# A graph kernel's front end: two blocks in float32 made one block in half-float parts, table stored in 49 blocks of 1 MB

## The chip, the cores and the metric

One core of a Trainium2 chip runs the whole program as one launch. The metric is the device time of one execution in microseconds (us), the median of a few executions. The engines are TensorE (PE; PEld is its weight load), VectorE (DVE), ScalarE (ACT), GpSimd (POOL) and SyncE (SP), which here only issues DMAs. Each engine runs its own instruction list in order; they meet at semaphores, and at the barrier that ends every block of the program.

## What is computed

Four graph layers over 6250 nodes with 64 features and 206250 edges, with layer norms between them. The first is a relational layer, and only its first step is touched here:

```python
# N=6250 nodes, D=64 features, R=32 relations, E=206250 edges sorted by dst
gathered = x[src]                                   # [E, D]
seg = dst * R + edge_type
per_node_rel = segment_sum(gathered, seg, N * R).reshape(N, R, D)
x = layernorm(x + einsum('nri,rio->no', per_node_rel, weight))   # weight [32, 64, 64]
# then: three GCN layers and a linear layer, layernorm;
#       an edge MLP with a GRU update, layernorm;
#       one more GCN layer, layernorm
```

The kernel computes the relational layer as a table and a lookup: `rel_table[n*R + r] = x[n] @ weight[r]` for every node and relation, and then, for each edge, the row `src*R + edge_type` is fetched and added at `dst`.

## The kernel before

Nodes are padded to 49 blocks of 128 (`NB`), edges stand in 1612 tiles of 128 (`ET`). `build` (L1417 on) runs the stages one after another; each is a block of its own with a barrier at its end.

- `load` (L208) brings src, dst, rel (806 KB each) and all weights and biases in with 21 DMAs on SP's queue. ACT and DVE wait for all of them (semaphore `loaded`), then DVE makes `src_rel`, the row number of each edge, and `local`, dst less the first destination of its tile. That first destination is spread to all partitions by four float32 matmuls (L252). DVE also scales the weights of later layers (`bounds`, `ww`).
- `relation_table` (L316) loads the relation weights `w0` (64 partitions x 2048) and `xT` (64 partitions x 6272), and for each of the 49 blocks of nodes multiplies: four matmuls of 512 columns (L354), float32, contraction over 64 partitions. They fill four of the eight banks of PSUM. DVE copies the left 1024 columns out and ACT the right 1024 (L364) into `y`, a ring of two whole blocks, and SP stores the block, 1 MB, in one DMA (L466). Copies of block b wait for the store of block b-2, matmuls of block b for the copies of block b-2.
- Between its copies DVE does a search: for 25 groups of 128 node pairs it counts over 1612 tile starts (`count_tiles`, L395), POOL then fetches 8 finer starts for each pair (L374, 25 gathers), DVE picks one (`find_grains`), POOL fetches 1 KB of edges for each pair (L379, 25 gathers), and DVE splits these (`split_rows`, L423 to L434).
- `first_pass` (L481) follows behind the barrier. POOL issues 1612 gathers from `rel_table` (L576), PE sums rows by destination (L600), and on the side the graph's counts are built (L591, L542). The later layers read the counts, not the table.
- The rest (`layer_norm`, `graph_layers`, `edge_mlp_sum`, `gru`) takes its turn after that. `graph_layers` reads one flag, `fast`, which `first_pass` computes from `wides` and the counts. Where it is set, a layer is a dense product with the counts.

Of the kernel before, what the change touches and what calls it, by code (L numbers as in the profile page):

```python
# [42 lines left out]
FAR = 8192  # L43
PER = BANK // P
# [38 lines left out]
def alloc(nc, ctx):  # L83
# [58 lines left out]
    m.firsts_passed = free_h[:, PG * P // 2:PG * P // 2 + ET // 2].bitcast(BF16)  # L142
    m.pair_hi = m.acc[:, R * D:R * D + PG * P].bitcast(I32).rearrange("p (g e) -> p g e", g=PG)
    m.firsts = m.rows.rearrange("p b d -> p (b d)")[:, 2 * R * D:2 * R * D + ET]
# [40 lines left out]

    m.always = edge_semaphores(sem, "", RING0)
# [15 lines left out]
    m.norm_step, m.norm_stored, m.norm_steps = sem("norm_step"), sem("norm_stored"), 0  # L202
# [5 lines left out]
def load(nc, m, a):  # L208

    with nc.semaphore("loaded") as loaded, nc.semaphore("iotas") as iotas, nc.semaphore("ready") as ready, \  # L210
            nc.semaphore("based") as based, nc.semaphore("ident_zero") as ident_zero, \
            nc.semaphore("sized") as sized, nc.semaphore("bounded") as bounded, nc.Block() as block:
        row_bias = [(m.bout, "bout"), (m.bh, "bh"), (m.b2, "b2"), (m.b3, "b3"),
                    (m.wc, "wc")]
        plain = [(m.src, "src"), (m.dst, "dst"), (m.rel, "rel"),
                 (m.w1, "w1"), (m.ww[0:D, 0:3, :], "w1"), (m.ww[D:P, 0:3, :], "w1"), (m.ww[0:D, 3, :], "w3"),
                 (m.ww[D:P, 3, :], "w3"), (m.wout, "wout"), (m.wab, "wab"), (m.w2, "w2"), (m.w3, "w3")]
        bhh = m.cur[:, 0:3, :].rearrange("p b d -> p (b d)")
# [4 lines left out]
        total = 16 * (len(row_bias) + len(plain) + len(of_gru) + 1)  # L223

        @block.sync
        def _(sp):
            for t, name in plain:
                sp.dma_start(t if isinstance(t, bass.AP) else t[:], a[name]).then_inc(loaded, 16)
# [87 lines left out]
def relation_table(nc, m, weights, xT, table, grain_firsts, grain_rows):  # L316
# [4 lines left out]
    with ExitStack() as ctx:  # L321
# [36 lines left out]
        def copy(e, b, copied, lo):  # L358
            e.wait_ge(multiplied, b + 1)
            if b >= 2:  # L360
                e.wait_ge(stored[b % 2], 16 * (b // 2))
# [1141 lines left out]
```

## Time and profile before

| what | us |
|---|---|
| median of 3 executions | 5366.65 (5365.69 to 5373.88) |
| profiled execution: its own time | 5366.68 |
| profiled execution: span | 5364.9 |
| `load`, to the barrier | 0 to 31.6 |
| wait for `w0` and `xT` | 31.6 to 44.1 |
| 49 blocks of the table, to the barrier | 44.1 to 384.6 |
| `first_pass` | 384.6 to about 2404 |
| the rest | about 2404 to 5364.9 |

Share of the span: PE 75% busy, DVE 58%, POOL 58%, ACT 43%. Such shares are means over stages with different limits, so the table is to be read by stage: what the front is worth is the distance from 0 to 384.6 us.

### The profile page before, as it was taken

Reading aid. Unit: us, or ns where it says so; the run is one execution under the profiler, and the core shown is the slowest. Engines: PE = TensorE matmul, PEld = TensorE weight load, DVE = VectorE, ACT = ScalarE, POOL = GpSimd, SP = SyncE. Lnnn points to the kernel's source line nnn. Section 1 sums busy time; section 2 is a strip of 40 time slices with the busy share of each in tenths; the row PEclk is TensorE's granted clock in tenths of the full one; section 3 lists DMA queues with packets and bytes.
Section 4 is the critical chain, followed back from the end, with each engine's and each line's share of the span. In section 5 each row is a group of like instructions: output and inputs, shape, how many; then the busy total and the mean of one; then the engine's idle time right before and its main releaser. Section 6 shows DMA issues by size and latency. Waiting matters only on the chain. (4 is left out here: it accounts for less than half of the span.)

```text
span 5364.9 us, 108843 instructions
## 1 busy us (share of the span) xinstructions
PE 4035.5 (75%) x21969; PEld 2743.9 (51%) x21969; DVE 3085.6 (58%) x8679; ACT 2305.4 (43%) x6137; POOL 3110.4 (58%) x3284
## 2 busy tenths in 40 slices
PE   7986666666666666667998588888888887888747
PEld 2333333333333333334555576677667766767723
DVE  3347777777777777763112555666666665565551
ACT  1126666666666666651100244444444444444320
POOL 0127777777777777760000377777777777777500
PEclk9995555555555555557998799999999999999978
DMA  3341121112111211125763333333333333333234
GB/s 135 158 161 45 44 50 44 44 44 50 44 44 44 50 44 44 44 62 210 279 271 127 93 105 104 104 105 105 104 105 105 104 104 105 104 105 104 70 141 166
DMA packets 403202, 533.05 MB, mean 99 GB/s; under 512 B 90860, under 2 KB 312460, under 8 KB 396716
## 3 DMA queue, kind: packets, MB, share of 16 engines
q1 hardware_dynamic: 297948, 369.90, 19.8%
q0 software_dynamic: 105168, 162.05, 13.6%
q8 instruction: 48, 0.79, 0.1%
q14 instruction: 38, 0.31, 0.0%
HBM read 432.81 MB, written 98.81 MB: 99 GB/s over the span
## 5 line engine op out<-in xcount | busy, mean ns | idle before, releaser
L1100 POOL DMA_INDIRECT store<-p_table,store x1612 | 1539.9, 955 | 1118.7 <-ACT store L1059 628.1
L576 POOL DMA_INDIRECT store<-rel_table,store x1612 | 1521.4, 944 | 572.8 <-issue 490.8
L600 PE MATMUL ps<-store 128*65 128x128 f32 x3224 | 1071.5, 441 | 540.6 <-DMA store<-rel_table,store 308.3
L1131 PE MATMUL ps<-arena,ident 128*128 128x128 f32 x3224 | 781.3, 326 | 372.6 <-DVE arena L1171 344.0
L600 PEld LDWEIGHTS ps<-store 128*65 128x65 f32 x3224 | 488.6, 212 | 944.4 <-DVE arena L650 671.3
L1072 ACT ACTIVATE arena<-ps 128x128 f32<-128x128 f32 x1612 | 447.6, 278 | 1112.8 <-PE ps L1134 1013.8
L1180 DVE TENSOR_TENSOR arena<-arena,ps 128x128 f32 x1612 | 464.3, 288 | 663.6 <-PE ps L1141 352.9
L1131 PEld LDWEIGHTS ps<-arena,ident 128*128 128x128 f32 x3224 | 525.0, 204 | 597.6 <-DVE arena L1171 558.1
L542 ACT CAST arena<-ps 128x392 fp8e4<-128x392 f32 x784 | 801.6, 1022 | 0.0
L650 DVE TENSOR_TENSOR arena<-arena,ps 65x128 f32 x1612 | 451.9, 280 | 538.0 <-PE ps L600 461.2
L540 ACT ACTIVATE arena<-ps,less 128x392 bf16<-128x392 f32 x784 | 460.4, 587 | 622.4 <-PE ps L591 609.2
L1134 PE MATMUL ps<-arena 128*128 128x128 f32 x3224 | 667.1, 291 | 0.0
L1141 PE MATMUL ps<-store,arena 128*128 128x128 f32 x3224 | 666.7, 291 | 0.2 <-ACT arena L1072 0.2
L1171 DVE SCALAR_TENSOR_TENSOR arena<-wc,attr,store 128x128 f32<-128x128 f32 x1612 | 560.0, 347 | 145.8 <-DMA store<-p_table,store 123.5
L769 PE MATMUL ps<-arena,store 128*128 128x512 fp8e4 (+1 forms) x2548 | 537.1, 369 | 108.0 <-DMA arena<-counts 108.0
L631 DVE TENSOR_TENSOR los<-ps,rel 128x512 bf16<-128x512 f32 x784 | 533.2, 680 | 0.0
L1141 PEld LDWEIGHTS ps<-store,arena 128*128 128x128 f32 x3224 | 532.8, 208 | 0.4 <-issue 0.4
L1134 PEld LDWEIGHTS ps<-arena 128*128 128x128 f32 x3224 | 531.7, 207 | 0.0
L591 PE MATMUL ps<-keys,los 128*128 128x98 bf16 x3136 | 407.7, 281 | 141.5 <-DVE keys L634 138.9
L1125 PE MATMUL ps<-ident,store 128*128 128x128 f32 x1612 | 467.0, 290 | 34.7 <-DVE store L1163 32.2
L1163 DVE TENSOR_SCALAR store<-iota,local 128x128 f32<-128x128 f32 x1612 | 481.6, 300 | 0.0
L1066 ACT COPY arena<-ps 128x128 f32<-128x128 f32 x1612 | 429.4, 266 | 75.2 <-PE ps L1125 67.7
(158 smaller groups left out, 3173.6 us busy)
## 6 DMA issues: line engine op xcount, KB each, us to landing
arena<-counts SPq DMA_DIRECT2D x196, 784.0 KB, 7.3
arena<-q_table SPq DMA_DIRECT2D x1612, 64.0 KB
rel_table<-arena SPq DMA_DIRECT2D x49, 1024.0 KB, 3.8
counts<-arena SPq DMA_DIRECT2D x49, 784.0 KB, 3.4
store<-rel_table,store POOLq DMA_INDIRECT x1612, 2.5
store<-p_table,store POOLq DMA_INDIRECT x1612, 2.5
p_table<-arena SPq DMA_DIRECT2D x1, 3136.0 KB, 12.6
q_table<-arena SPq DMA_DIRECT2D x1, 3136.0 KB, 14.2
```

Source lines behind the costliest of these rows:

```text
L542: act.copy(m.block_counts[:, k, :, v * WIN:(v + 1) * WIN].rearrange("p h (q n) -> p q h n", n=PAIR), sums.rearrange("p (q h n) -> p q h n" ...
L576: pool.indirect_dma_start(feat[:, u, 0:D], None, table, bass.IndirectOffsetOnAxis(ap=stage[:, u:u + 1], axis=0)).then_inc(landed[u], 16)
L600: nc.tensor.matmul(m.ps[0:D + 1, u % 3, 0:P], feat[:, u, :], onehot[:, u, :], start=True, stop=True).then_inc(summed, 1)
L631: dve.tensor_tensor(m.los[:, v % 2, :, :], lo_iota.unsqueeze(1).broadcast_to([P, SLOTS, P]), m.pair_lo[:, bass.ds(w * SLOTS, SLOTS)].unsqu ...
L769: add = nc.tensor.matmul(m.ps[:, k % 4, 0:n * P], m.parts[:, l % 2, b, :], m.ring[:, slot(k), 0:n, b * P:(b + 1) * P], start=b == 0, stop= ...
L1100: pool.indirect_dma_start(m.feat[:, u, :], None, table, bass.IndirectOffsetOnAxis(ap=m.stage[:, u:u + 1], axis=0)).then_inc(landed[u], 16)
L1125: nc.tensor.transpose(m.ps[:, 2 + u % 2, 0:P], m.onehot[:, u % RING, :], m.ident[:]).then_inc(spread, 1)
L1131: nc.tensor.matmul(m.ps[:, 4 + u % 2, 0:HID], m.ident[:], act_in[:, u % 2, :], start=True, stop=False)
L1134: nc.tensor.matmul(m.ps[:, 4 + u % 2, 0:HID], turned_hot[:, u % 2, :], window_q[:, u % HALF, :], start=False, stop=True).then_inc(hidden, 1)
L1141: nc.tensor.matmul(m.ps[:, u % 2, 0:P], act_out[:, u % 2, :], m.onehot[:, u, :], start=True, stop=True).then_inc(summed, 1)
L1163: dve.tensor_scalar(m.onehot[:, u, :], m.iota[:], m.local[:, bass.ds(i * RING + u, 1)], None, ALU.is_equal).then_inc(compared, 1)
L1171: dve.scalar_tensor_tensor(act_in[:, u % 2, :], m.wc[:], m.attr[:, bass.ds(g, 1)], m.feat[:, u % RING, :], op0=ALU.mult, op1=ALU.add).then ...
```

## The change

`load` and `relation_table` become one function, `front`, without a barrier between them.

- **Half-float parts.** `w0` and `xT` are loaded twice each, into partitions 0 to 63 and 64 to 127. ACT scales them by numbers made from their sums of squares and rounds to float16. DVE computes the remainder of `w0` (all 128 partitions) and that of `xT` (the lower 64 partitions). One float32 matmul of 64 rows becomes two float16 matmuls of 128 rows into the same bank. The copies out of PSUM multiply by `unscale`.
- **Units.** The 49 blocks are cut in 98 units of 1024 columns; four units fit in PSUM. ACT copies two of three units, DVE the third. `y` is a ring of six units, three blocks, and SP still stores whole blocks of 1 MB. The copy of unit u waits for the store of block u//2-3.
- **Search.** The count over 1612 tile starts becomes one over 202 starts of 64 grains, done at the beginning; POOL fetches 64 starts in place of 8. `x` is also loaded by rows, for its sum of squares.
- **Loads.** The order on SP's queue is: starts, `w0` twice, `x`, `xT` twice, edges, tile starts (spread by the DMA), then the 20 small ones. ACT takes the absolute values of `w1` and `b1` after waiting for all of them, ahead of its first copy.
- **Semaphores** of the later stages are shared and count on from where they stand.

```diff
-            for b in range(NB):
-                for q in range(4):
-                    k = nc.tensor.matmul(m.ps[:, 4 * (b % 2) + q, :], m.xT[:, b * P:(b + 1) * P],
-                                         w0[:, q * BANK:(q + 1) * BANK], start=True, stop=True)
...
+            pe.wait_ge(w_low, 1)
+            for u in range(units):
+                b, h = u // 2, u % 2
+                pe.wait_ge(x_low, piece_of(b) + 1)
+                if u >= 4:
+                    pe.wait_ge(act_copied if by_act[u - 4] else dve_copied, copies_before(u - 4) + 1)
...
+                for q in range(2):
+                    for k in range(2):
+                        last = nc.tensor.matmul(m.ps[:, 2 * (u % 4) + q, :], x_parts[:, b * P:(b + 1) * P],
+                                                w_parts[:, k, h * half + q * BANK:h * half + (q + 1) * BANK],
+                                                start=k == 0, stop=k == 1)
...
+            act.wait_ge(w_landed, 32)
+            act.activation(w_parts[:, 1, :], wf, ACT.Square, accum_out=squares[:, 0:1]).then_inc(squared, 1)
+            act.wait_ge(x_landed, 16)
+            act.activation(x_parts[:, 0:NB * D], x_rows, ACT.Square, accum_out=squares[:, 1:2]).then_inc(squared, 1)
...
+            act.wait_ge(xT_landed, 32)
+            high(0)
+            act.wait_ge(loaded, total)
+            act.activation(size_w, m.w1[:], ACT.Abs).then_inc(sized, 1)
+            act.activation(size_b, m.b1[:], ACT.Abs).then_inc(sized, 1)
+            for u in range(units):
+                if u in (4, 10, 16):
+                    high(u // 6 + 1)
+                if by_act[u]:
+                    act.wait_ge(multiplied, u + 1)
+                    if u >= ring:
+                        act.wait_ge(stored[u // 2 % 3], 16 * (u // ring))
+                    act.activation(y[:, u % ring, :], sums_of(u), ACT.Copy, scale=unscale[:]).then_inc(act_copied, 1)
...
+            chores = {22: bound, 5: lambda: low(1), 11: lambda: low(2), 17: lambda: low(3), 20: localize, 23: relate, 26: gates,
+                      35: find_grains, 65: lambda: split_rows(0), 68: lambda: split_rows(1), 71: lambda: split_rows(2),
+                      74: lambda: split_rows(3), 77: lambda: split_rows(4), 80: gather_wide}
```

PE at the start of the table, before (`w0_loaded` is both loads of the stage):

```order
L354 MATMUL ps<-arena 128x512 [waits w0_loaded]
L354 MATMUL ps<-arena 128x512 x7
L354 MATMUL ps<-arena 128x512 [waits rel_dve_copied,rel_act_copied]
L354 MATMUL ps<-arena 128x512 x3
L354 MATMUL ps<-arena 128x512 [waits rel_dve_copied,rel_act_copied]
```

and now (`x_low` and `w_low` are the remainders made by DVE):

```order
L338 MATMUL ps<-squares,arena 128x2 [waits ones_made,squared]
L352 MATMUL ps<-arena,store 128x512 [waits x_low,w_low]
L352 MATMUL ps<-arena,store 128x512 x3
L352 MATMUL ps<-arena,store 128x512 [waits x_low]
L352 MATMUL ps<-arena,store 128x512 x3
```

Eight matmuls a block stand where four stood, and four units can be computed before the first copy.

ACT, from its first instruction to its first copies, before:

```order
L312 ACT_TABLE_LOAD [waits loaded]
L312 ACTIVATE arena<-w 64x192 [waits iotas]
L313 ACTIVATE arena<-b 128x192
L212 UNCONDITIONAL_BRANCH
L454 UNCONDITIONAL_BRANCH [waits barrier_Pool_Activation_PE_DVE_SP_release]
L364 COPY arena<-ps 128x1024 [waits rel_multiplied] x2
L364 COPY arena<-ps 128x1024 [waits stored0,rel_multiplied]
```

and now:

```order
L369 ACTIVATE store,squares<-arena 128x3136 [waits x_landed]
L371 ACT_TABLE_LOAD
L371 ACTIVATE squares<-scale 128x2 [waits rooted]
L373 ACTIVATE arena<-arena,scale 128x2048 [waits scaled]
L364 ACTIVATE store<-arena,scale 128x1664 [waits xT_landed]
L377 ACTIVATE arena<-w1 64x192 [waits loaded]
L378 ACTIVATE arena<-b1 128x192
L386 ACTIVATE arena<-ps,unscale 128x1024 [waits rel_multiplied] x3
L364 ACTIVATE store<-arena,scale 128x1536
```

ACT's wait for `loaded`, the last of all loads, stands ahead of its first copy, L386.

SP, from the last load to the stores, before and now:

```order
L461 DMA arena<-in_w0 64x2048
L462 DMA arena<-in_xT 64x6272
L466 DMA rel_table<-arena 128x2048 [waits rel_dve_copied,rel_act_copied] x49
L321 UNCONDITIONAL_BRANCH [waits stored1,stored0]
```

```order
L300 DMA bgru<-in_bih 128x192
L300 DMA arena<-in_bhh 128x192
L304 DMA rel_table<-arena 128x2048 [waits rel_act_copied]
L304 DMA rel_table<-arena 128x2048 [waits rel_act_copied,rel_dve_copied]
L304 DMA rel_table<-arena 128x2048 [waits rel_dve_copied,rel_act_copied]
```

The stores keep their number and size; what moved is that all loads stand ahead of them in one run, and that a block's two halves may both come from ACT.

## Rows read from the trace of the kernel before

**Rows 1.** Busy time by stage: PE, PEld, DVE, ACT, POOL; then clock, DMA share, GB/s.

```profile
0.00:31.60 31.60, 6.67 (x10) 2.98 (x10) 8.66 (x33) 1.90 (x3) 0.97 (x8) 1.00 0.35 108
31.60:44.10 12.50, 0.00 (x0) 0.00 (x0) 1.98 (x3) 0.00 (x0) 0.78 (x2) 1.00 0.79 170
44.10:384.60 340.50, 334.87 (x392) 130.37 (x392) 124.55 (x137) 49.59 (x49) 47.40 (x50) 1.00 0.41 161
```

**Rows 2.** Timeline of the first block's copies: start, us, engine, what, idle before.

```profile
51.36 1.01 ACT L364 COPY arena<-ps 128x1024 f32<-128x1024 f32 x1 [32.58 <-PE ps L354]
51.43 1.22 DVE L364 COPY arena<-ps 128x1024 f32<-128x1024 f32 x1 [17.77 <-PE ps L354]
...
52.74 0.34 SPq L466 DMA_DIRECT2D rel_table<-arena  x1
...
58.19 1.01 ACT L364 COPY arena<-ps 128x1024 f32<-128x1024 f32 x1 [5.82 <-PE ps L354]
```

**Rows 3.** Stretches of loads: edges; small ones; `xT`; `x` with `attr`. Columns as in Rows 1.

```profile
3.00:9.00 6.00, 0.00 (x0) 0.00 (x0) 0.00 (x0) 0.00 (x0) 0.00 (x0) 1.00 1.00 391
...
9.00:17.00 8.00, 0.00 (x0) 0.00 (x0) 0.18 (x1) 0.13 (x1) 0.00 (x0) 1.00 0.49 95
...
36.00:42.00 6.00, 0.00 (x0) 0.00 (x0) 0.00 (x0) 0.00 (x0) 0.00 (x0) 1.00 0.99 201
...
2404.00:2417.00 13.00, 4.86 (x23) 4.89 (x24) 0.63 (x1) 0.00 (x0) 0.00 (x0) 0.50 0.78 188
```

**Rows 4.** Groups by line, POOL, 384.6 to 2404 us: count, busy, mean ns, idle before.

```profile
L576 POOL DMA_INDIRECT store<-rel_table,store x1612 | 1521.4, 944 | 572.8 <-issue 490.8 <-ACT store L533 82.0
```

**Rows 5.** Weight loads of one line each: duration in ns, least, median, most.

```profile
L354 PEld LDWEIGHTS ps<-arena x20: 283/333/333, 44.1 to 59.7; 64*128 64x128 f32 x20
L1220 PEld LDWEIGHTS ps<-wab,arena x98: 183/187/187, 2978.1 to 2998.9; 64*128 64x128 f32 x98
```

**Rows 6.** Timeline, PEld: second and third weight load of the first graph layer's products.

```profile
2471.57 0.15 PEld L769 LDWEIGHTS ps<-arena,store 128*128 128x128 f16 x1 [0.27 <-issue]
2472.00 0.15 PEld L769 LDWEIGHTS ps<-arena,store 128*128 128x128 f16 x1 [0.28 <-issue]
```

**Rows 7.** Short stretches of later stages, columns as in Rows 1.

```profile
2472.00:2476.00 4.00, 4.00 (x14) 1.60 (x13) 0.00 (x0) 0.00 (x0) 0.00 (x0) 0.70 1.02 422
2476.00:2480.00 4.00, 4.00 (x20) 1.85 (x19) 0.00 (x0) 0.00 (x0) 0.00 (x0) 1.00 1.03 422
...
3304.00:3334.00 30.00, 23.10 (x161) 18.53 (x161) 17.23 (x66) 12.32 (x50) 22.69 (x25) 1.00 0.40 105
3334.00:3336.00 2.00, 0.83 (x4) 0.84 (x5) 1.40 (x6) 0.00 (x0) 1.39 (x3) 0.64 0.26 64
3336.00:3338.00 2.00, 2.00 (x11) 2.00 (x11) 0.75 (x3) 0.55 (x3) 1.55 (x2) 0.50 0.35 97
```

**Rows 8.** The stretch in which the first block's store runs, columns as in Rows 1.

```profile
52.00:54.00 2.00, 2.00 (x4) 0.96 (x3) 2.00 (x2) 0.37 (x1) 0.00 (x0) 1.00 0.29 123
54.00:56.00 2.00, 2.00 (x3) 0.68 (x3) 0.47 (x2) 0.00 (x0) 0.00 (x0) 1.00 0.97 401
56.00:58.00 2.00, 2.00 (x4) 0.72 (x3) 0.00 (x0) 0.00 (x0) 0.00 (x0) 1.00 0.00 0
```

**Rows 9.** DMA issues: destination and source, count, KB each, median us to landing.

```profile
rel_table<-arena SPq DMA_DIRECT2D x49, 1024.0 KB, 3.8
```

**Rows 10.** Timeline, DVE: the first and the last operation of one `split_rows`.

```profile
311.91 0.81 DVE L423 TENSOR_SCALAR arena<-arena 128x640 int32<-128x640 int32 x1
...
315.44 0.17 DVE L434 TENSOR_SCALAR wide<-arena 128x5 f32<-128x5 f32 x1
```

**Rows 11.** The stretch of the 25 gathers of edges, columns as in Rows 1.

```profile
273.00:303.00 30.00, 30.00 (x37) 11.79 (x36) 4.90 (x4) 4.05 (x4) 22.69 (x25) 1.00 0.74 255
```

**Rows 12.** Timeline, SP: the program's first load.

```profile
0.74 0.42 SPq L228 DMA_DIRECT2D src<-in_src  x1
```

**Rows 13.** Timeline: the table's last store, and ACT's first instruction of the first pass.

```profile
380.34 0.32 SPq L466 DMA_DIRECT2D rel_table<-arena  x1
384.64 0.40 ACT L533 COPY store<-src_rel 128x11 int32<-128x11 int32 x3 [4.59 <-PEq L321]
```

**Rows 14.** Costliest groups of the page, the graph layers' products: count, busy, mean ns, idle.

```profile
L769 PE MATMUL ps<-arena,store 128*128 128x512 fp8e4 (+1 forms) x2548 | 537.1, 369 | 108.0 <-DMA arena<-counts 108.0
```

More of the change, by code:

```diff
@@ L183, in sem @@
         return ctx.enter_context(nc.semaphore(name))
+    m.firsts_landed, m.rows_landed = sem("firsts_landed"), [sem(f"rows_landed{k}") for k in range(PG // 5)]
     m.always = edge_semaphores(sem, "", RING0)
@@ L201, in alloc @@
     m.multiplied = sem("multiplied")
-    m.norm_step, m.norm_stored, m.norm_steps = sem("norm_step"), sem("norm_stored"), 0
+    m.step, m.steps = sem("step"), 0
+    m.stored, m.stores = [sem(f"stored{k}") for k in range(6)], [0] * 6
+    m.loaded, m.loads = sem("loaded"), 0
     m.copied = [sem("dve_copied"), sem("act_copied")]
@@ new lines, in low, with localize @@
+            def low(k):
+                lo, hi = pieces[k]
+                dve.wait_ge(x_high, k + 1)
+                dve.scalar_tensor_tensor(x_parts[D:P, lo * P:hi * P], xf[D:P, lo * P:hi * P], scale[D:P, 1:2],
+                                         x_parts[D:P, lo * P:hi * P], op0=ALU.mult, op1=ALU.subtract).then_inc(x_low, 1)
+            def localize():
+                dve.wait_ge(edges_landed, 64)
+                dve.memset(m.local[:, ET:], 0.0)
+                dve.tensor_tensor(m.local[:, 0:ET], m.dst[:], firsts, ALU.subtract)
@@ L451, in _, with gather_wide @@
[L451 to L468 removed]
+            def gather_wide():
+                dve.wait_ge(step, at)
+                dve.tensor_reduce(m.wides[:], wide[:], axis=AX.X, op=ALU.add)
@@ new lines, in _ @@
+            for u in range(units):
+                if u in chores and u == 22:
+                    chores[u]()
+                if not by_act[u]:
+                    dve.wait_ge(multiplied, u + 1)
+                    if u >= ring:
+                        dve.wait_ge(stored[u // 2 % 3], 16 * (u // ring))
+                    dve.tensor_scalar(y[:, u % ring, :], sums_of(u), unscale[:], None, ALU.mult).then_inc(dve_copied, 1)
+                if u in chores and u != 22:
+                    chores[u]()
@@ L1389, in gru @@
     t = m.h[:]
-    with nc.semaphore("step") as step, nc.Block() as block:
+    step, steps0 = m.step, m.steps
+    m.steps += 9
+    with nc.Block() as block:
         @block.vector
@@ L1424, in build, with _ @@
         m = alloc(nc, ctx)
[L1425 to L1427 removed]
+        front(nc, m, a, rel_table)
         first_pass(nc, m, rel_table, counts)
[L1429 to L1440 removed]
+        with nc.Block() as block:
+            @block.sync
+            def _(sp):
+                sp.dma_start(m.x[:], a["x"].rearrange("(b p) d -> p b d", p=P)).then_inc(m.loaded, 16)
+                sp.dma_start(m.attr[:], a["attr"]).then_inc(m.loaded, 16)
+        sums_to_rows(nc, m, D + 1, m.ident[0:D + 1, 0:D + 1], m.rows, D + 1)
+        degrees(nc, m)
+        with nc.Block() as block:
+            @block.sync
+            def _(sp):
+                sp.wait_ge(m.loaded, m.loads + 32)
         layer_norm(nc, m, m.rows[:, :, 0:D])
@@ L1478 @@
     from_grain = _np.stack([edges[:, k * GRAIN:k * GRAIN + ET * P].reshape(2, NGRAIN, GRAIN) for k in range(P // GRAIN)], 2)
+    grain_firsts = _np.full((SUPERS * SUPER,), FAR, _np.int32)
+    grain_firsts[:NGRAIN] = edges[1, 0:ET * P:GRAIN]
     x = _np.zeros((NP, D), v["x"].dtype)
```

438 lines of the change are left out of this document (222 added, 216 removed).

## The prediction

> **What bounds the kernel now.** I read the trace by stage first. The front takes 384.6 us, of which 340.5 are the 49 blocks of the table; PE is busy in 334.9 of these [rows 1]. The timeline of one block shows why: ACT's copies start at 51.36 and at 58.19, 6.83 us apart, and ACT had sat idle 5.8 us until PE was done [rows 2]. The store is issued when both copies have ended. Nothing but PE bounds the table, and DMA is busy for 0.41 of the time [rows 1]. Ahead of it, from 31.6 to 44.1, all wait for `w0` and `xT`, which come in at 201 GB/s [rows 1, 3]. Behind it stands the first pass: POOL issues 1612 gathers of 944 ns with 0.30 us between them (490.8 us of "issue" in all), 1.25 us each, 2012 of its 2019 us [rows 4]. POOL alone sets that, and the change does not touch it. I leave the time behind the front, 5366.68 - 384.6 = 4982.1 us, as it is. So the question is when the first pass starts.
>
> **Which clock the front has.** The clock column says 1.00 there, but the durations speak against it. A weight load of 64x128 float32 takes 333 ns in the table and 187 ns later, also at 1.00 [rows 5]. PE's time per matmul record in the table is 334.9 / 392 = 0.854 us for 512 columns [rows 1], 2 clocks of 1.2 GHz per column. So the table runs at the lower level, 1.2 GHz, while PE is busy throughout with 64 rows. Half-float products of 128 rows and 512 columns start out 0.43 us apart, 512 / 1.2 GHz; the granted clock is 0.70 in the next 4 us and 1.00 behind them, where 20 records fit in 4 us [rows 6, 7]. For the upper level I take 512 / 2.4 GHz = 0.213 us.
>
> **The new price of a block, engine by engine.**
> PE: 8 matmuls, 8 x 0.213 = 1.7 us at 2.4 GHz, 8 x 0.43 = 3.4 us at 1.2 GHz, against 6.83.
> ACT: 66 of the 98 units at 1.01 us [rows 2] over 49 blocks, 1.36 us a block, and three casts of some 1.5 us (estimated by columns from 1.01 us for 1024).
> DVE: 32 units at 1.22 us [rows 2], 0.8 us a block, with its other work between.
> DMA: the store's busy share is 0.29 x 2 + 0.97 x 2 = 2.52 us for 1 MB [rows 8], 416 GB/s.
> So at the upper clock DMA is the longest, and 49 x 2.52 = 123.5 us is the floor of the table. The stores are 49 whole blocks as before; no byte is saved. The gain is all PE's, and it ends where the stores become the bound.
>
> Can a ring of three blocks keep DMA full? A slot's round is at worst two copies by ACT one after the other (2.0 us) and 3.8 us from issue to landing when alone [rows 9], with handovers 5.9 us. DMA needs 7.6 us for three blocks, so 1.7 us are to spare. DVE's chores could eat them: `split_rows` lasts from 311.91 to 315.61, 3.7 us [rows 10]. DVE's units are one and two blocks apart in turn (2.5 and 5.0 us). After units 68 and 74, chore and next copy take 3.7 + 1.2 = 4.9 us in a gap of 2.5 us, a delay of 2.4; the stores already queued cover about that. The larger comparison of `find_grains` (1600 numbers, not 200) and `localize` with `bound` are of the same size. If the cover fails, each of some seven chores costs up to 2 us. I take 5 us for all such holes, with 0 and 15 as ends.
>
> The gathers beside the stores: over the whole table DMA was busy 0.41 x 340.5 = 140 us, 16 more than the stores' 123.5 [rows 1]. That is the 50 gathers. While the 25 of edges run the share is 0.74 [rows 11], of which stores make 2.52 / 6.83 = 0.37: 0.37 x 30 = 11 us. The other 5 us are the 25 of starts. Before, all this lay in DMA's idle time. With the stores as the bound that cover is gone, and 11 us are added to the table. By their bytes alone (25 of 128 KB at 416 GB/s) it would be 7.9, the lower end.
>
> **When the stores can begin.** All loads stand in one queue. In order: the first is issued at 0.74 [rows 12] and its packets follow some 0.6 us later, as the store's do (52.74, busy from about 53.4) [rows 2, 8]: 1.3. `w0` twice, 1.05 MB at the 201 GB/s of a load into 64 partitions [rows 3]: 5.2. `x`, 0.78 x 13 = 10.1 us of DMA with 2.0 for `attr` in it [rows 3]: 8.1. `xT` twice, 3.2 MB at 201: 16.0. Edges, 2.5 MB at 391 to 416: 6.1. Starts: 0.3 and 2.0. The small loads, 0.49 x 8 [rows 3]: 3.9. The gathers of starts: 5. Sum 47.9, and 0.5 to landing: `loaded` is full at 48.4.
> This is the later of two gates. The other is the half-float parts: `xT` has landed near 32, cast and remainder take 1.6 and 2.0 (by columns again), so PE can begin near 36, but fills four units and no more, since ACT waits for `loaded` ahead of its first copy. ACT takes 0.6 for the two small activations and 1.9 for two copies. Store 0 is issued at 50.9, its packets run from 51.5. That is 2 us earlier than before (52.74) and no more: what the barrier and the float32 broadcast gave up is paid back by 4 MB of loads that were not there. SP could also be held up behind `x` with its 256-byte pieces, and issue the small loads late. I allow -5 and +8 us.
>
> **The sum.** 51.5 + 123.5 + 11 + 5 = 191.0 for the last packet. From a last packet to the first pass it is 1.1 us (issue 380.34, 0.6 and 2.6 of packets, 384.64) [rows 13]: 192.1. The front gets 384.6 - 192.1 = 192.5 us shorter. Against the profiled execution's own time, which is 1.8 us more than its span: 5366.68 - 192.5 = 5174.2. That execution is within 0.1 us of the median, 5366.65, so I predict 5174 us.
>
> For one transfer alone the Trainium skill, "DMA: Bandwidth & Descriptors", section "Anatomy of one DMA", fits 2.0 us plus bytes by 436 GB/s, 4.4 us for 1 MB; the trace has 3.8. As an estimate from that page, queued stores would take 2.4 us each and the sum would be 6 us lower, near 5168.
>
> **The rivals.**
> *The clock stays low* (0.13). PE does not settle at 2.4 GHz. For it: the old table ran 336 us at 1.2 GHz with PE busy throughout, and at the upper clock the new PE is busy 1.7 of 2.5 us, with a pause behind every unit. In the edge network the clock fell from 1.00 to 0.50 about a stretch of 2 us with 0.83 us of PE work [rows 7]. Against it: just before, 23.1 of 30 us busy at 1.00, pauses included, and the same kind of product had raised the clock in a few us [rows 7]. Where it falls, PE becomes the bound, has no pauses, and it may rise again. At 1.2 GHz for all of it a unit takes 4 x 0.43 = 1.72 us; 94 units behind the first copy at 50.0 are 162 us, then copy, store and barrier, 6 us: first pass at 218, time 5200.
> This mechanism stands in the Trainium skill, "TensorE: Matmul & The Clock Gate", section "A second HAM failure mode: psum-queue depth-cycling": short idle moments of PE between groups of matmuls can make the clock go to and fro. By that rule the time lies between 5174 and 5200; the trace has both outcomes.
>
> *The ring of three is too short* (0.12). With the queue full, landing takes longer, copies wait for it, DMA drains. At 0.3 us lost per block the time is 15 us longer, 5189. It decides from a landing over 7.6 - 2.1 = 5.5 us behind the start of a store's own packets.
>
> *Less than the sum* (0.07). Gathers by their bytes (3 us), no holes (5), loads 5 us earlier: 5161.
>
> *Slower than before* (0.015). `fast` depends on `wides`, which now comes from another search, over 202 starts of 64 grains. If one pair were marked wide, the graph layers would go edge by edge. By the nearest row, 1612 gathers at 1.25 us [rows 4], that is some 2015 us a layer; the dense form has 537.1 / 4 = 134 us of products a layer [rows 14]. One such layer outweighs the gain ten times. The search's formulas lead to the same grain, so I hold it hardly possible.
>
> *No change* (0.005): the table would have to stay at 6.8 us a block, which no row supports.
>
> **How the numbers follow.** The forecast's own case has 0.66, from 5163 to 5186. The range, 5158 to 5202, takes in the low clock and the short ring. What a measurement of this kernel can tell from no change is 0.2%, 11 us. Faster by more than that: 0.98; within it 0.005; slower 0.015.
>
> **What would show it.** Right: the first pass starts near 192; stores are issued 2.5 to 2.8 us apart; the DMA share is above 0.95 through the table; PE's products are 0.21 us apart and PE idles behind the copies; ACT's first copy comes behind a load. The clock rival shows products 0.43 us apart and PE busy without a pause. The ring rival shows a DMA share near 0.85 and copies released by stores. The sum is wrong if `loaded` comes before 43 or after 56, or if the first pass is no longer 2019 us long.

## The result and the profile after

| | before | after |
|---|---|---|
| median of 4 executions each, us | 5370.26 (5365.69 to 5375.86) | 5168.1 (5167.71 to 5175.15) |
| ratio | | 0.9626, 95% interval 0.961 to 0.9643 |
| profiled execution, its own time | 5366.68 | 5167.91 |
| its span | 5364.9 | 5166.1 |
| first pass starts (ACT's first copy of `src_rel`) | 384.64 | 191.18 |
| span behind that | 4980.3 | 4974.9 |

The kernel became 3.7% faster. The forecast was 5174.0 us, with a range from 5158 to 5202. Of the 198.8 us between the two profiled executions 193.5 lie ahead of the first pass, where the forecast had 192.5. The other 5.3 lie behind it, where it had none.

The busy time by stretch, of the profile after, answers to [rows 1]. The columns are those of [rows 1]. The first line is everything ahead of `loaded`, the second the table to the first pass, and the others are pieces of the table.

```profile
0.00:48.30 48.30, 5.64 (x18) 2.30 (x18) 18.13 (x64) 11.40 (x10) 26.50 (x33) 0.98 0.95 226
48.30:191.20 142.90, 97.01 (x378) 35.75 (x379) 72.96 (x97) 76.27 (x72) 26.13 (x28) 0.92 0.94 384
...
60.00:90.00 30.00, 22.61 (x91) 8.68 (x90) 18.83 (x36) 17.86 (x17) 0.00 (x0) 0.94 0.97 402
90.00:120.00 30.00, 21.90 (x87) 7.65 (x85) 12.99 (x12) 14.59 (x14) 16.07 (x17) 0.94 0.98 396
120.00:150.00 30.00, 18.58 (x77) 6.51 (x76) 15.07 (x19) 14.41 (x14) 7.57 (x8) 1.00 1.01 416
150.00:158.00 8.00, 4.89 (x18) 1.98 (x19) 7.97 (x12) 4.40 (x5) 0.00 (x0) 0.87 0.85 354
158.00:166.00 8.00, 5.61 (x23) 2.08 (x22) 7.30 (x12) 3.02 (x3) 0.00 (x0) 0.91 0.75 307
166.00:174.00 8.00, 7.70 (x29) 2.96 (x27) 2.82 (x3) 4.61 (x5) 0.00 (x0) 0.79 0.95 395
```

PE was busy in 334.9 of 340.5 us before [rows 1]; now it is in 97 of 143. DMA went from a share of 0.41 to 0.97 and more from 60 to 150 us. Behind 150 us the share falls to 0.85 and 0.75, and there DVE is busy in 7.97 and 7.30 of 8 us: from 140 to 165 us it does the five `split_rows` and its copies without a gap.

The costliest groups of the front, of the profile after: count, busy, mean ns, then the idle time ahead of them and what ended it.

```profile
L352 PE MATMUL ps<-arena,store 128*128 128x512 f16 x392 | 101.5, 408 | 59.7 <-ACT arena L386 24.8 <-DVE store L425 16.4 <-DVE arena L531 15.2
L386 ACT ACTIVATE arena<-ps,unscale 128x1024 f32<-128x1024 f32 x66 | 71.7, 1111 | 61.1 <-DMA rel_table<-arena 53.6 <-PE ps L352 7.5
L531 DVE TENSOR_SCALAR arena<-ps,unscale 128x1024 f32<-128x1024 f32 x32 | 41.0, 1283 | 70.5 <-DMA rel_table<-arena 53.2 <-PE ps L352 17.3
```

Before, ACT sat idle until PE was done [rows 2]. Now its copies wait 53.6 us for stores and 7.5 for PE, and PE in turn waits for the copies. A store now takes 5.9 us from issue to landing (median), against 3.8 [rows 9], since two or three stand in the queue at once:

```profile
rel_table<-arena SPq DMA_DIRECT2D x49, 1024.0 KB, 5.9
```

How the table begins and ends, from the timeline of after (start, us, engine, what, idle before in brackets). It answers to [rows 2, 13].

```profile
33.18 1.68 ACT L364 ACTIVATE store<-arena,scale 128x1664 f16<-128x1664 f32 x1 [8.91 <-DMA arena<-in_xT]
34.90 1.95 DVE L425 SCALAR_TENSOR_TENSOR store<-arena,scale,store 64x1664 f16<-64x1664 f32 x1 [8.24 <-ACT store L364]
37.00 5.05 PE L352 MATMUL ps<-arena,store 128*128 128x512 f16 x16 [16.43 <-DVE store L425]
...
48.26 0.36 ACT L377 ACTIVATE arena<-w 64x192 f32<-64x192 f32 x1 [13.40 <-DMA arena<-in_bhh]
48.78 3.09 ACT L386 ACTIVATE arena<-ps,unscale 128x1024 f32<-128x1024 f32 x3
50.02 8.81 PE L352 MATMUL ps<-arena,store 128*128 128x512 f16 x32 [7.97 <-ACT arena L386]
50.95 8.81 SPq L304 DMA_DIRECT2D rel_table<-arena  x5
...
191.18 0.40 ACT L600 COPY store<-src_rel 128x11 int32<-128x11 int32 x3 [5.58 <-PEq L247]
```

PE has four units ready at 42 us and then idles 7.97 us, because ACT waits 13.4 us for the last small load, `bhh`. DMA is nearly empty meanwhile: its share is 0.26 from 46 to 48.3 us and 0.13 from 48.3 to 51. The first store is issued at 50.95; the forecast had 50.9.

### The profile page after: what moved, and what is told of

Same layout as the page of the kernel before. It is cut to its first block and busy times, and to the rows that moved or that the text cites. A ratio compares the mean times of both kernels' runs of the same rounds, so it can differ in the third digit from the quotient of the medians.

```text
span 5166.1 us, 108909 instructions
## 1 busy us (share of the span) xinstructions
PE 3799.5 (74%) x21963; PEld 2643.0 (51%) x21963; DVE 3046.8 (59%) x8667; ACT 2337.3 (45%) x6164; POOL 3109.4 (60%) x3284
```

## The experiments

Each run is judged by when its first pass starts, read as above (191.18 in after, 384.64 in before). The whole time is given beside it, but it differs from execution to execution by more than most of the edits are worth; the section on the reasons shows where that comes from. Single executions of before that ran beside the kernels gave 5369.44 us (first four kernels) and 5368.44 (next four). Nine executions beside the last four gave a median of 5371.62.

### What the half-float parts bought

Two kernels keep the new front, its casts and remainders too, but compute the table in float32 with one matmul where two stood. The trace shows a float32 matmul as two records and a float16 one as one record, so 196 float32 matmuls and 392 float16 ones both stand there as x392. The first has 64 rows, as before:

```diff
-                    for k in range(2):
-                        last = nc.tensor.matmul(m.ps[:, 2 * (u % 4) + q, :], x_parts[:, b * P:(b + 1) * P],
-                                                w_parts[:, k, h * half + q * BANK:h * half + (q + 1) * BANK],
-                                                start=k == 0, stop=k == 1)
+                    last = nc.tensor.matmul(m.ps[:, 2 * (u % 4) + q, :], xf[0:D, b * P:(b + 1) * P],
+                                            wf[0:D, h * half + q * BANK:h * half + (q + 1) * BANK],
+                                            start=True, stop=True)
```

> The new front with the old product: one float32 matmul of 64 rows per bank on the unscaled w0 and xT, and copies with scale 1. Loads, ring, units, search and stores as in the changed kernel. Theory (the gain is the products'): the table runs at the old 6.8 us a block, PE busy throughout with 0.854 us per record, first pass near 50 + 46.5 x 6.83 = 370 us at the earliest (PE starts at 37 with four units ahead), 376 at the likeliest, time near 5355. Rival (merging the stages, the shorter search and the longer ring give a good part of the gain): clearly under 5330.

The second takes all 128 rows, in which `xT` and `w0` stand twice, and halves the sum in the copy:

```diff
-                    last = nc.tensor.matmul(m.ps[:, 2 * (u % 4) + q, :], xf[0:D, b * P:(b + 1) * P],
-                                            wf[0:D, h * half + q * BANK:h * half + (q + 1) * BANK],
+                    last = nc.tensor.matmul(m.ps[:, 2 * (u % 4) + q, :], xf[0:P, b * P:(b + 1) * P],
+                                            wf[0:P, h * half + q * BANK:h * half + (q + 1) * BANK],
```

> As the kernel with float32 products, but over all 128 rows, which hold w0 and xT twice: it computes twice the product, and the copies multiply by 0.5. Same number, type and width of matmuls as with 64 rows. Theory (64 rows are what kept PE at 1.2 GHz in the table of before): the clock rises, 0.427 us per record, 3.4 us a block, first pass near 48 + 48 x 3.42 + 8 = 220 us, time near 5197. Rival 1 (float32 products of 512 columns always take 0.854 us a record, or the clock is held at 1.2 GHz early in the program): same as with 64 rows, near 5355. Rival 2 (clock goes to and fro): between.

Measured: with 64 rows the first pass starts at 378.96 (5360.16 us), with 128 rows at 220.37 (5195.9 us). The PE groups of the first kernel (matmuls, weight loads), then of the second:

```profile
L351 PE MATMUL ps<-arena 64*128 64x512 f32 x392 | 335.2, 1058 | 17.0 <-DVE store L424 16.6 <-DVE st L458 0.5
...
L351 PEld LDWEIGHTS ps<-arena 64*128 64x128 f32 x392 | 130.1, 333 | 219.5 <-issue 218.5 <-DVE st L458 1.0
```

```profile
L351 PE MATMUL ps<-arena 128*128 128x512 f32 x392 | 172.2, 602 | 21.5 <-DVE store L424 16.6 <-ACT arena L385 4.5 <-DVE st L458 0.5
...
L351 PEld LDWEIGHTS ps<-arena 128*128 128x128 f32 x392 | 75.5, 193 | 117.0 <-issue 116.3 <-DVE st L458 0.7
```

Per record that is 335.2 / 392 = 0.855 us against 172.2 / 392 = 0.439 (1.71 against 0.88 us a matmul), and 333 against 193 ns for a weight load. The number of rows alone doubles the speed. It is not a cost of few rows: behind the edge network 64 and 128 rows of 256 columns take the same time in after,

```profile
L1287 PE MATMUL ps<-wgru,arena 128*128 128x256 f32 x98 | 21.4, 380 | 0.7 <-PEq L1278 0.7
L1287 PE MATMUL ps<-wab,arena 64*128 64x256 f32 x98 | 21.4, 377 | 0.7 <-PEq L1278 0.7
```

at 21.4 / 98 = 0.218 us a record, two clocks of 2.4 GHz a column. So the kernel before ran its table at 1.2 GHz, as the prediction read it from durations, and it is the table of 64 rows that stayed there although PE was busy throughout.

The rest of the first kernel's edits is therefore worth 384.64 - 378.96 = 5.7 us: the one stage without a barrier, the finer copies and the earlier start. It starts its first pass 3 us behind the expected 376; its last product ends at 373.55, and the last copy and store stand between the two. The move to 128 rows is worth 158.6 us, and the move from one float32 matmul to two in float16 the last 29.2. With float32 over 128 rows a block takes 3.5 us and PE is the bound.

### Is PE still the bound, or is DMA?

The next kernel leaves out the second of the two products, which halves PE's work. The output lacks the low parts of `w0` and `xT`.

```diff
-                    for k in range(2):
+                    for k in range(1):
...
-                                                start=k == 0, stop=k == 1)
+                                                start=True, stop=True)
```

> The changed kernel with only the first of the two float16 products per bank (the remainder of w0 is left out of the sum, so the table is less exact); everything else stands. PE's work in the table is halved. Theory (stores and gathers on the DMA queue bound the table): nothing changes, first pass at 191 plus or minus 2, time 5168 plus or minus 6, stores still 2.6 to 2.7 us apart. Rival (PE at a clock that goes down and up costs time in the table): 5 to 20 us less.

And one more stores the first half of each block again, 0.5 MB more a block, into a tensor that nobody reads:

```diff
+                sp.dma_start(extra[b * P:(b + 1) * P, :], y[:, 2 * b % ring, :]).then_inc(stored[b % 3], 16)
```

> The changed kernel, with every block's first half stored a second time to a table that nothing reads: 1.5 MB a block instead of 1 MB, in two DMAs. Theory (DMA is the bound of the table at 416 GB/s): 1.26 us more a block, 49 x 1.26 = 62 us more, first pass near 253, time near 5230. Rival (PE, ACT or the waits between them are the bound and DMA has room): under 40 us more.

Measured: half of PE's work moved the first pass from 191.18 to 190.71 (5178.51 us in all; the section on the reasons returns to this). The half block more moved it to 247.79 (5229.94 us), 56.6 us later, 1.155 us a block. Stretches of the first kernel and then of the second, columns as in [rows 1]:

```profile
60.00:90.00 30.00, 17.13 (x50) 4.74 (x48) 20.02 (x37) 19.08 (x18) 0.00 (x0) 0.77 1.00 412
90.00:120.00 30.00, 17.17 (x40) 3.50 (x38) 11.80 (x11) 13.03 (x12) 17.84 (x19) 0.58 1.01 399
```

```profile
60.00:90.00 30.00, 14.67 (x54) 5.46 (x55) 15.11 (x28) 13.85 (x12) 0.00 (x0) 0.86 1.01 414
...
150.00:180.00 30.00, 17.00 (x64) 5.89 (x64) 8.99 (x9) 9.97 (x10) 0.00 (x0) 0.94 1.02 423
```

PE is not the bound of the table any more, and DMA is. With half the work PE did lose its clock (0.58 granted), and that cost nothing. The added half block should have cost 2.52 / 2 = 1.26 us; it cost 0.1 less. With more stores queued the DMA share is 1.01 and 1.02 in these stretches, so a part of the new bytes went into holes that the kernel after has: 0.1 x 49 = 5 us of them at 416 GB/s, 4 us at the 423 of the last line.

### What the gathers cost

Thirteen gathers of 128 KB more, by the starts, into a scratch buffer, ahead of the 25 of edges; the same in the kernel after and in the one before:

```diff
+            for g in range(13):
+                if g >= 2:
+                    pool.wait_ge(m.again_landed[g % 2], 16 * (g // 2))
+                pool.indirect_dma_start(again[:, g % 2, :], None, a["grain_rows"],
+                                        bass.IndirectOffsetOnAxis(ap=super_i[:, g:g + 1], axis=0)
+                                        ).then_inc(m.again_landed[g % 2], 16)
```

> The changed kernel with 13 more gathers of 128 KB each into a buffer that nothing reads, issued by POOL while it would wait for the search (between the 25 gathers of starts and the 25 of edges). Theory (the stores' queue is the bound and the gathers have lost their cover): by the 11 us estimated for 25 such gathers, 13 cost 5.7 us; by bytes 4.1 us; first pass at 195 to 197 in place of 191.2. Rival (they fit in what DMA leaves free): 191.2.

> The kernel before with the same 13 more gathers at the same place of its program. Theory: PE is the bound and DMA busy for 0.41 of the table, so nothing changes, first pass at 384.6 plus or minus 0.5. Rival (gathers cost what they cost anywhere): about 5 us more.

Measured: first pass at 194.37 in the changed kernel, 3.2 us later (5180.2 us), and at 384.78 in the one before, 0.1 later (5366.93). Before, the gathers were free, as the prediction said. Now each costs 3.2 / 13 = 0.25 us. They were issued from 51.6 to 88.8 us, beside the stores. Their bytes alone, 13 x 0.131 MB at 416 GB/s, are 4.1 us, so a part of these too fell into holes. For the 25 gathers of edges that gives 25 x 0.25 = 6 us where the sum had 11. This is worked out from 13 added ones and not measured on the 25 themselves.

### The ring

```diff
-    ring = 6
+    ring = 4
...
-                             ).then_inc(stored[b % 3], 16)
+                             ).then_inc(stored[b % 2], 16)
...
-                        act.wait_ge(stored[u // 2 % 3], 16 * (u // ring))
+                        act.wait_ge(stored[u // 2 % 2], 16 * (u // ring))
```

> The changed kernel with y as a ring of four units, two blocks, in place of six, three blocks; the copy of unit u waits for the store of block u//2-2. Theory (a slot's round is 2.0 us of copies and 3.8 us from issue to landing, so two blocks need 5.9 us where DMA needs 5.0): 2.95 us a block at best, up to 3.4 where copies and landing wait for each other; first pass at 205 to 225. Rival (the ring has nothing to do with it): 191.

Measured: 210.47 and 5189.4 us. ACT's copies now wait 73.1 us for stores, and the DMA share falls to 0.80 to 0.85 in most of the table. One group and two stretches of this kernel:

```profile
L386 ACT ACTIVATE arena<-ps,unscale 128x1024 f32<-128x1024 f32 x66 | 71.6, 1112 | 81.2 <-DMA rel_table<-arena 73.1 <-PE ps L352 8.1
```

```profile
60.00:90.00 30.00, 20.64 (x82) 7.57 (x80) 16.91 (x28) 16.54 (x15) 0.00 (x0) 0.94 0.82 341
...
150.00:180.00 30.00, 19.85 (x77) 7.00 (x76) 25.35 (x36) 13.10 (x13) 0.00 (x0) 0.94 0.80 331
```

So a ring that is too short looks as the second rival said: a share of 0.82 with copies released by stores. Two blocks cost 19.3 us. Three are enough outside the chores, by the shares of 0.97 to 1.01 in after; a ring of four blocks was not run.

### The wait for the small loads

ACT's wait for all 20 small loads, with the two absolute values behind it, moves from ahead of the first copy to unit 12:

```diff
-            act.wait_ge(loaded, total)
-            act.activation(size_w, m.w1[:], ACT.Abs).then_inc(sized, 1)
-            act.activation(size_b, m.b1[:], ACT.Abs).then_inc(sized, 1)
             for u in range(units):
+                if u == 12:
+                    act.wait_ge(loaded, total)
```

> The changed kernel with ACT's wait for all loads and its two absolute values moved from ahead of unit 0 to ahead of unit 12. Theory (DMA's bytes are the bound from the first load to the last store): stores begin near 43 in place of 51, but behind the loads still in the queue; only the gap of some 3 us between the last load and the first store closes: first pass near 188, time near 5165. Rival (the wait for all loads is worth the 8 us by which the stores are held back): near 183.

Measured: first pass at 187.07, 4.1 us earlier, 5172.3 us. The timeline of this kernel shows the first store:

```profile
39.90 1.11 ACT L387 ACTIVATE arena<-ps,unscale 128x1024 f32<-128x1024 f32 x1 [4.03 <-PE ps L352]
...
44.27 17.30 SPq L304 DMA_DIRECT2D rel_table<-arena  x7
```

It is issued 6.7 us earlier than in after (50.95), and 4.1 of these remain: the loads that still come in then share DMA with the first stores, as the expectation's theory (188) had it and its rival (183) had not. What is won is the time in which DMA stood nearly empty between the last load and the first store: from 45 to 50 us its share was 0.40 in after and is 1.13 here. So `loaded` was the gate, as predicted.

### Loads into 64 partitions

`w0` and `xT` are laid out twice in DRAM and come in by one DMA each into all 128 partitions. The bytes that move are the same.

```diff
-            for rows in (slice(0, D), slice(D, P)):
-                sp.dma_start(xf[rows, :], a["xT"]).then_inc(xT_landed, 16)
+            sp.dma_start(xf, a["xT"]).then_inc(xT_landed, 16)
...
-        "x": x, "xT": x.T,
+        "x": x, "xT": _np.concatenate([x.T, x.T]),
```

> Change: `w0` and `xT` are laid out twice in DRAM, so that each comes in by one DMA into 128 partitions, where the kernel after loads the same 64 rows twice, by two DMAs into 64 partitions each. The bytes that move are the same 4.26 MB. Theory (a load into 64 partitions moves 201 GB/s, as in the trace of before and of after, and one into 128 some 400): these bytes take 10.6 us instead of 21.2, `loaded` is full near 38 instead of 48.3, the first store is issued near 40.5 and the first pass starts near 180.6, with a time near 5158 and the usual 5 us about it. Rival (the two halves of a tensor already run beside each other, and what holds them is the source or the queue): nothing before 48 us changes, first pass at 191.

Measured: first pass at 183.30, 7.9 us earlier; median 5163.86 us of 4 executions, ratio to before 0.962 (0.9605 to 0.9634). The first stretch of after and of this kernel:

```profile
0.00:30.00 30.00, 0.59 (x2) 0.50 (x2) 14.89 (x62) 9.68 (x8) 12.44 (x19) 1.00 0.96 201
```

```profile
0.00:30.00 30.00, 2.65 (x7) 1.23 (x8) 16.91 (x63) 11.37 (x9) 10.33 (x17) 1.00 0.90 298
```

and, from its timeline, ACT's first part of `xT`, the end of its wait for the small loads, and the first store:

```profile
24.12 1.68 ACT L362 ACTIVATE store<-arena,scale 128x1664 f16<-128x1664 f32 x1 [0.89 <-DMA arena<-in_xT]
...
38.88 0.36 ACT L375 ACTIVATE arena<-w 64x192 f32<-64x192 f32 x1 [13.08 <-DMA arena<-in_bhh]
...
41.58 1.32 SPq L302 DMA_DIRECT2D rel_table<-arena  x2
```

`xT` is there 9 us sooner and the first store goes out 9.4 us sooner. The load of `xT` into 64 partitions, a DMA share of 0.99 at 201 GB/s [rows 3], was thus no full use of DMA: for the same bytes the engines are occupied about twice as long as by the edges' load into 128 (1.00 at 391), and the two halves do not help each other. The Trainium skill, "DMA: Bandwidth & Descriptors", section "Rules for kernel authors", says that two transfers to disjoint partition halves serialize and advises one transfer to 128 partitions; by this run, the trace agrees. Of the 9.4 us 7.9 reach the first pass, 183.30 where 180.6 was expected. Where the other 1.5 stay isn't shown; the share from 60 to 90 us is 0.94 here, and 0.97 in after.

### Fewer loads ahead of the table

In addition `x` isn't loaded. The sum of squares is taken from `xT`, and the wait for the small loads stands at unit 12 as above.

```diff
-            sp.dma_start(x_rows.rearrange("p (b d) -> p b d", d=D), a["x"].rearrange("(b p) d -> p b d", p=P)).then_inc(x_landed, 16)
...
-            act.wait_ge(x_landed, 16)
-            act.activation(x_parts[:, 0:NB * D], x_rows, ACT.Square, accum_out=squares[:, 1:2]).then_inc(squared, 1)
+            act.wait_ge(xT_landed, 16)
+            act.activation(x_parts, xf, ACT.Square, accum_out=squares[:, 1:2]).then_inc(squared, 1)
```

> Change: the above, and without the load of `x` (the sum of squares for the scale is taken from `xT`, which holds the same numbers), and with ACT's wait for the last small load moved behind its twelfth unit. It should show how much of the time ahead of the table was loads in one queue. Theory: 8 us of `x` go too and the wait for the small loads (the first copy then hangs on the parts of `xT` alone), so that the first pass starts near 170 and the time is near 5147. ACT has more to do between the landing of `xT` and the first copy (a square over 6272 columns, about 5 us, and the scale), so that the stores may begin no earlier than 30 us after all. Rival (the stores and the loads only trade places in DMA, which is the bound of both): what was moved ahead of the small loads costs the same behind, and the first pass starts near 176.

Measured: first pass at 177.37, median 5159.9 us of 4 (ratio 0.9608, 0.9594 to 0.9623). Lines of its timeline:

```profile
16.10 5.43 ACT L366 ACTIVATE store<-arena 128x6272 f16<-128x6272 f32 x1 [5.48 <-DMA arena<-in_xT]
...
32.39 1.11 ACT L383 ACTIVATE arena<-ps,unscale 128x1024 f32<-128x1024 f32 x1 [4.85 <-PE ps L349]
...
35.29 23.22 SPq L301 DMA_DIRECT2D rel_table<-arena  x10
```

and a stretch ahead of the first store, columns as in [rows 1]:

```profile
30.00:35.00 5.00, 4.51 (x14) 1.72 (x15) 0.39 (x2) 2.03 (x2) 3.99 (x4) 1.00 0.10 23
```

The expected 170 was too low. The rival's 176 is near the number, but not by its mechanism: loads and stores did not trade places in DMA, since the loads were done by about 28 us and DMA stood nearly empty (a share of 0.10) until the first store. `xT` has landed at 16, but the square (5.43 us), the scale, the casts of both operands on ACT and the two remainders on DVE stand in a row before the first product, at 30.5, so that the first store goes out at 35.3 and not near 30. That is some 5 of the 7.4 us above the expected 170. The other 2 lie behind it: from the first store to the first pass it is 142.1 us, against 140.2 in after. The gate ahead of the table is now the chain from the landing of `xT` through ACT and DVE, no longer the last loads.

### The chores

```diff
-                      35: find_grains, 65: lambda: split_rows(0), 68: lambda: split_rows(1), 71: lambda: split_rows(2),
-                      74: lambda: split_rows(3), 77: lambda: split_rows(4), 80: gather_wide}
+                      35: find_grains, 65: lambda: split_rows(0), 71: lambda: split_rows(1), 77: lambda: split_rows(2),
+                      83: lambda: split_rows(3), 89: lambda: split_rows(4), 92: gather_wide}
```

> Change: DVE's five `split_rows` stand behind units 65, 71, 77, 83 and 89 and the last sum behind 92, in place of 65, 68, 71, 74, 77 and 80. In the kernel after, DVE is busy without a gap from 140 to 164 us, one chore and one copy taking 4.8 us per 3 units, in which DMA could store one and a half blocks in 3.8; DMA's share falls to 0.85, 0.75 and 0.95 in three stretches of 8 us behind that. Theory (those are the holes, and only there DVE is late): the share stays at 1.00, the first pass starts 3.6 us sooner, at 187.6. Rival (the fall is of PE's clock, 0.91 and 0.79 in the same stretches): the holes stay, first pass at 191.

Measured: first pass at 188.35 (expected 187.6), 2.8 us earlier, although the first store went out 0.45 us later (51.40): 3.3 us. The stretches of this kernel:

```profile
150.00:158.00 8.00, 6.27 (x27) 2.15 (x25) 6.61 (x10) 4.78 (x5) 0.00 (x0) 1.00 0.99 414
158.00:166.00 8.00, 5.92 (x25) 2.06 (x24) 6.57 (x10) 3.85 (x4) 0.00 (x0) 1.00 1.01 418
166.00:174.00 8.00, 5.75 (x24) 2.06 (x24) 5.76 (x9) 4.99 (x5) 0.00 (x0) 1.00 0.90 373
```

The shares of 0.85 and 0.75 are gone. The holes were DVE's, one chore and one copy in 4.8 us for every block and a half, whose stores take 3.8. The granted clock, 0.79 to 0.91 there in after, is 1.00 now: it fell and rose with PE's waits and was no cause, as the kernel with one product also shows: its first pass came no later at 0.58. The median of its 4 executions was 5173.9 us, above that of after (5168.1), with overlapping spreads (5166.8 to 5178.96). Here the whole time can't show what the trace shows plainly; the next section tells why.

### All together

The last kernel is the short loads with the spread chores.

> Change: both of the former, the short loads and the spread chores. If their gains lie apart, as the theory has it (one ahead of the stores, one between them), they add: first pass 3.6 us sooner than with the short loads alone, near 166, time near 5143 with the usual 5 us about it. Rival: with the loads of the edges and the gathers now beside the stores, the spread chores have less room, and one of the gains is lost.

Measured: first pass at 174.12, 17.1 us earlier than in after, and 3.2 earlier than with the short loads alone: the two gains add. The expected 166 was worked out from the 170 that the short loads had missed; of the 3.6 us expected from the chores 3.2 came. The median of 5 executions is 5152.44 us (5147.86 to 5160.01), the ratio to before 0.9596 (0.9583 to 0.9609), against 0.9626 (0.961 to 0.9643) for after. This is the best version found. Its DMA share from 30 to 35 us is 0.07, so the time ahead of the first store is still open.

## Why the prediction was right, and where not

**PE's clock.** Right, and now shown by the pair of float32 kernels. The products of after are busy 101.5 / 392 = 0.259 us each, near 0.213 and not 0.43. The rival of the low clock did not come; its price was sound, since the kernel with 3.5 us of PE a block had its first pass at 220.4 where the rival had 218. The granted clock did go down in pieces (0.79 from 166 to 174 us in after, 0.58 from 90 to 120 us in the kernel with one product), and that cost nothing, since DMA was the bound. The Trainium skill, "TensorE: Matmul & The Clock Gate", section "A second HAM failure mode: psum-queue depth-cycling", has such a clock that goes to and fro under short idle moments; the trace agrees in the clock, but the time the prediction gave that case did not come.

**The start of the stores.** The sum came out, 50.9 against 50.95, and `loaded` 48.4 against 48.3, but two of its terms were off against each other. `xT` should have landed at 31.4 (1.3 + 0.3 + 5.2 + 8.1 + 16.0 + 0.5) and ACT saw it at 33.18, 1.7 us late. What stands behind it, priced at 17.0 us, took 15.1. The sum put all 25 gathers of starts, 5 us, behind `xT`; the trace has POOL issue 12 of them before 33.18. At 0.2 us each that is 2.4 us on the other side of `xT`, about the size of both errors; no run tests it. SP was held up behind `x`, as the prediction allowed: the issue of `xT` lasted 10.8 us. It had caught up before the small loads mattered. The timeline of after, SP:

```profile
2.88 0.80 SPq L289 DMA_DIRECT2D arena<-in_x  x1
3.73 10.77 SPq L291 DMA_DIRECT2D arena<-in_xT  x2
14.54 0.58 SPq L293 DMA_DIRECT2D dst<-in_dst  x1
```

**The table.** From the first packets (51.5) to the last (190.1, by 191.18 - 1.1) it took 138.6 us where the sum had 139.5. Stores were issued 2.8 us apart on the mean, the upper end of what was forecast, and the share was clearly below the forecast 0.95 only from 150 to 166 us, 0.85 and 0.75. The ring of three was not too short: what a short ring does, 0.80 to 0.85 in most of the table, came only with a ring of two.

Two terms of this part of the sum were mis-sized. The gathers of edges stood at 11 us and cost about 6: the share of 0.74 in [rows 11] less the stores' 0.37 gave them 11 us for bytes worth 7.9, and even 7.9 was too high, as they fill holes as well. The holes stood at 5 us. With 123.5 for the stores and 6 for the gathers some 9 are left for them, inside their range of 0 to 15. The chores were their largest part, 3.3 us by the run that spreads them, and 4 to 5 us of holes could be filled with more stores. The rest of the 9 isn't resolved further. At a full queue the kernel with more stores has 423 GB/s, 2.48 us for 1 MB, where the sum took 2.52. The Trainium skill, "DMA: Bandwidth & Descriptors", section "Anatomy of one DMA", makes its fit for transfers that GpSimd issues; these stores are SP's. The prediction's estimate of 2.4 us from it led to 5168 and so to the measured time. That was luck: the trace has 2.48 and the table took the length of the other sum, and the 6 us lie elsewhere.

**Less than the sum.** This rival lowered gathers, holes and loads together. Only the gathers went its way.

**Slower than before.** No pair was marked wide at the cost of an edge-by-edge layer: the dense products of the graph layers stand in after as before, 2548 of them with a mean of 369 ns [rows 14].

**Behind the first pass.** This is the term that missed: "I leave the time behind the front, 5366.68 - 384.6 = 4982.1 us, as it is." It was 5167.91 - 191.18 = 4976.7, 5.3 us less by the unrounded numbers, nearly the whole difference between 5174.2 and 5167.91. The first pass itself kept its length. The POOL groups give first and last start of the gathers, first in after, then in before:

```profile
L643 POOL DMA_INDIRECT store<-rel_table,store x1612: 940/944/961, 192.2 to 2203.0; - x180
...
L1167 POOL DMA_INDIRECT store<-p_table,store x1612: 940/944/6688, 2831.3 to 4857.4; - x180
```

```profile
L576 POOL DMA_INDIRECT store<-rel_table,store x1612: 940/944/961, 385.6 to 2396.8; - x180
...
L1100 POOL DMA_INDIRECT store<-p_table,store x1612: 940/945/6691, 3025.6 to 5055.5; - x180
```

The edge network takes 2029.9 us from first to last gather in before and 2026.1 in after. That is 3.8 of the 5.3 us. The one before with 13 more gathers has 2029.4, and the other kernels with the new front, which share the code of after there, have 2025.6 to 2028.8. What decides it was not found.

A second difference of this kind is larger. The product with W2 behind the edge network takes 11.1 us in the profiled executions of before and after and in those of six of the twelve other kernels, and 18.7 to 20.8 in the other six, in the same code. From the kernel with one product, then from after:

```profile
L1287 PE MATMUL ps<-w,arena 128*128 128x64 f32 x98 | 20.8, 416 | 0.8 <-PEq L1098 0.8
```

```profile
L1287 PE MATMUL ps<-w,arena 128*128 128x64 f32 x98 | 11.1, 275 | 0.8 <-PEq L1098 0.8
```

and the two stretches of 20 us in which it lies, in the same order, columns as in [rows 1]:

```profile
4856.00:4876.00 20.00, 17.39 (x95) 16.55 (x92) 4.17 (x12) 2.71 (x9) 1.35 (x2) 0.68 0.04 9
4876.00:4896.00 20.00, 12.23 (x57) 12.07 (x57) 8.46 (x5) 4.56 (x4) 0.00 (x0) 0.50 0.00 0
```

```profile
4857.00:4877.00 20.00, 16.27 (x137) 15.34 (x135) 7.48 (x17) 6.32 (x14) 1.05 (x2) 0.99 0.03 8
4877.00:4897.00 20.00, 13.92 (x101) 13.73 (x102) 9.48 (x9) 4.48 (x7) 0.00 (x0) 0.75 0.00 1
```

The granted clock is 0.68 and 0.50 in the one and 0.99 and 0.75 in the other; why it fell there is not shown. The kernel with one product has its first pass 0.5 us earlier than after, and still took 5178.51 us. The span behind the start of the first pass is 4973.6 to 4980.3 us in the eight kernels with 11.1 us, and 4983.0 to 4988.8 in the six others. The spread-chores kernel had 19.3 us in its profiled execution. An execution with this product at the upper clock should end some 8 to 10 us sooner, by 18.7 to 20.8 less 11.1. The nine executions of before lie from 5364.72 to 5366.59 (four) and from 5371.62 to 5374.54 (five). That these two groups differ by the same clock is argued from the distance, and was not traced for each.

So the right number came from a front that was right to 0.9 us, with terms in it that were wrong and cancelled (gathers against holes, the landing of `xT` against what follows it), which is luck, and a rest that is known only to about 5 us either way.

## What to carry to other kernels

Ask, when a faster engine takes a stage, what had hidden beside it: here a gather of 128 KB was free before and cost 0.25 us behind, and DVE's chores made holes in stores only once the stores were the bound. Duplicate operands that come in twice into halves of the partitions should be one transfer into 128, and chores on an engine that also feeds the stores should be spread over the stage. When loads are shortened, look at the DMA share between the last load and the first store: here it fell to 0.10, and the chain of ACT and DVE had become the gate. Judge an edit worth 3 us by the moment at which its stage ends in the trace, not by the whole time, when the rest of the program has a spread of 10.

## What was not expected of the hardware

- A float32 table of 64 rows stayed at 1.2 GHz for 335 us with PE busy throughout, 0.855 us a record of 512 columns (two records a matmul); with 128 rows it took 0.439. The clock column said 1.00 in both, so durations are the ones to read there.
- A load into 64 partitions has a DMA share of 0.99 at 201 GB/s, and one into 128 has 1.00 at 391 [rows 3]. The share tells that engines are occupied, not that bytes flow.
- The same product of 98 records took 11.1 or 18.7 to 20.8 us at one place of the program, by a granted clock that falls in some kernels and not in others.
